# Turning the attention probabilities on VectorE, and the down projection in two 32-column tiles

**Profiler page.** One profiled execution on the slowest core, in us unless ns is written; L12 is line 12 of the kernel. 1 busy time (PEld: TensorE's weight loads), 2 busy tenths in 40 slices (PEclk: granted clock), 3 DMA queues, 4 the chain that ended last, 5 costly groups with the idle time before them and its releaser, 6 DMA issues.

```text
span 394.2 us, 14975 instructions
## 1 busy us (share of the span) xinstructions
PE 372.9 (95%) x5714; PEld 283.8 (72%) x5714; DVE 261.0 (66%) x388; ACT 282.1 (72%) x599; POOL 258.2 (65%) x290
## 2 busy tenths in 40 slices
PE   3999698999999999999999999999999999999885
PEld 3566465787787778777778778777877777777662
DVE  0565968666776777676766677677767676667411
ACT  2635574877788777887777778877778877777641
POOL 5653577777777778887776777777888776723311
PEclk9999899999999999999999999999999999999988
DMA  6649543455555545555555555455555555333311
GB/s 228 231 146 314 176 118 115 129 176 169 176 181 162 169 152 151 169 164 174 184 173 165 174 179 175 162 160 162 154 167 158 181 168 170 107 97 111 105 47 53
DMA packets 37977, 62.61 MB, mean 159 GB/s; under 512 B 8316, under 2 KB 17018, under 8 KB 37658
## 3 DMA queue, kind: packets, MB, share of 16 engines
q1 hardware_dynamic: 24810, 28.86, 25.4%
q10 hardware_dynamic: 13104, 32.85, 25.2%
HBM read 28.02 MB, written 8.50 MB: 93 GB/s over the span
## 4 chain that ended last, share of the span: by engine, by line
PE 78%; issue 9%; DVE 5%; DMA 3%; POOL 2%; ACT 1%; SPq 1%; ACTq 0%; DVEq 0%; POOLq 0%
PE ps_k L465 14%; PE ps_k L405 13%; PE ps L393 12%; PE ps_f L377 7%; PE ps_g L419 7%; PE ps_g L445 7%; PE ps_h L361 4%; PE ps_h L356 4%; PE ps_g L430 3%; PE ps_g L455 3%; DMA bk<-ct 2%; DMA cols<-columns 1%; POOL su L778 1%; PE ps_g L382 1%; POOL x L786 1%
## 5 line engine op out<-in xcount | busy, mean ns | idle before, releaser
L793 POOL TENSOR_TENSOR wk<-w3s,bc 128x512 f32<-128x512 f32 x28 | 36.1, 1288 | 66.2 <-ACT pa L594 66.2
L465 PE MATMUL ps_k<-su,wo 128*128 128x256 f32 x256 | 65.6, 399 | 1.1 <-ACT wo L631 1.1
L405 PE MATMUL ps_k<-wk,x 128*128 128x256 f32 x256 | 63.8, 392 | 2.7 <-ACT su L670 1.4
L644 ACT ACTIVATE y<-ps,cols,pa 128x256 f32<-128x256 f32 x64 | 32.7, 560 | 39.5 <-PE ps L393 39.4
L393 PE MATMUL ps<-x,w 128*128 128x256 f32 x256 | 60.7, 380 | 0.0
L405 PEld LDWEIGHTS ps_k<-wk,x 128*128 128x128 f32 x256 | 46.0, 189 | 18.1 <-issue 13.2
L465 PEld LDWEIGHTS ps_k<-su,wo 128*128 128x128 f32 x256 | 47.0, 193 | 9.7 <-ACT wo L631 1.3
L786 POOL TENSOR_TENSOR x<-x,su 128x512 f32<-128x512 f32 x32 | 34.9, 1091 | 28.3 <-ACT su L670 28.3
L766 POOL TENSOR_TENSOR x<-x,yc 128x512 f32<-128x512 f32 x32 | 41.2, 1286 | 16.4 <-DVE yc L966 16.4
L393 PEld LDWEIGHTS ps<-x,w 128*128 128x128 f32 x256 | 46.4, 190 | 6.0 <-issue 0.8
L992 DVE TENSOR_REDUCE smax<-ps_g 128x32 f32<-128x512 f32 x32 | 22.1, 691 | 33.6 <-PE ps_g L419 33.5
(11 more groups left out here) (112 smaller groups left out, 758.9 us busy)
## 6 DMA issues: line engine op xcount, KB each, us to landing
bc<-rows_dram ACTq DMA_DIRECT2D x28, 448.0 KB, 5.0
bk<-ct SPq DMA_DIRECT2D x128, 64.0 KB
vx<-vt SPq DMA_DIRECT2D x128, 64.0 KB, 1.9
bv<-vx SPq DMA_DIRECT2D x128, 64.0 KB
outT<-su ACTq DMA_DIRECT2D x32, 256.0 KB, 2.1
xin<-xT ACTq DMA_DIRECT2D x28, 256.0 KB, 2.8
su<-wdec ACTq DMA_DIRECT2D x1, 1935.0 KB, 8.4
su<-wdec ACTq DMA_DIRECT2D x1, 1920.0 KB, 9.8
```

Of the source, the lines that this page charges most:

```text
L405: mm = pe.matmul(ps_k[:, a * D:(a + 1) * D], x2[:, slot, c * S + a * P:c * S + (a + 1) * P], wk[:, par, c, :], start=(c == 0), stop=(c == ...
L465: mm = pe.matmul(ps_o[:, o * S:(o + 1) * S], wo[:, par, c, o * P:(o + 1) * P], ot[:, c * S:(c + 1) * S], start=(c == 0), stop=(c == C - 1) ...
L793: pool.tensor_tensor(wk[:, par, :, :], wks[:, :, :], bc[:, par, R_DK:R_DK + D].unsqueeze(1).to_broadcast([P, C, D]), ALU.mult).then_inc(wk ...
```

**Old kernel.**

- median of 3 runs: 395.87 us (392.73 to 402.78)
- profiled execution: 395.97 us, span 394.2 us
- granted TensorE clock, mean: 0.989 of full speed
- TensorE matmul busy: 372.9 us (95%)
- ScalarE busy: 282.1 us (72%)
- VectorE busy: 261.0 us (66%)
- GpSimd busy: 258.2 us (65%)
- share of the chain that ended last: PE 78%, issue 9%, DVE 5%, DMA 3%, POOL 2%

**Reference program.**

```python
x = x + L0(x)   # down to 64, relu, up to 256, + x; weights scaled and shifted per row
x = x + L1(x)   # 256x256 with per-row style and demodulation, clipped
# L2:
kx = modulated_linear(x, s, ...).reshape(B, N, 16, 16)
q = k = v = kx
A = softmax(einsum('bnhd,bnjd->bnhj', q, k) / sqrt(16))
out = einsum('bnhj,bnjd->bnhd', A, v).reshape(B, N, 256)
x = x + modulated_linear(out, s, ...)
# L3:
U = (mu @ W_dec + b_dec).reshape(B, 257, 30)
param = einsum('bik,kj->bij', U, V)
x = x + einsum('bsd,bde->bse', x, param[:, :-1]) + param[:, -1]
```

**Change tried.** The probabilities are turned by one 32x32-block transpose on VectorE (SBUF to SBUF, tile `pt`) in the place of four TensorE transposes. ScalarE lays them out from there one step earlier, behind its copy of the turned attention output and ahead of its DMA issues. Its scaling of `w1` moves ahead of the exponential; GpSimd makes the probabilities ahead of `x3`. Scores and weighted sum have another order of heads; the masks and the DMAs follow it, with the values going by way of DRAM. The down product is issued as two 32-column tiles, and the decoder's product has 30 columns in place of 34.

```diff
-    PB_N = PB_U + C * KP
+    PB_N = PB_U + C * K
...
             def keys_to_diagonal(b, slot):
                 after(sp, ct_ready, b)
                 after(sp, s_done, b - 2)
-                for q in range(NQ):
-                    sp.dma_start(bk[32 * q:32 * q + 32, slot, q, :], ct[32 * q:32 * q + 32, :]).then_inc(bk_in[slot], 16)
-
-
-            def values_to_rows(b, slot):
+                for q in range(2):
+                    for a in range(2):
+                        part = slice(64 * q + a, 64 * q + 64, 2)
+                        sp.dma_start(bk[part, slot, 2 * q + a, :], ct[part, :]).then_inc(bk_in[slot], 16)
+
+            def values_out(b, slot):
                 after(sp, vt_ready, b)
                 if b >= 2:
                     sp.wait_ge(bv_in[slot], quarters_count(b - 2, slot))
-                for a in range(2):
-                    for n in range(2):
-                        sp.dma_start(vx[n:P:2, slot, a * D:(a + 1) * D], vt[a:P:2, slot, n * D:(n + 1) * D]).then_inc(vx_in[slot], 16)
+                sp.dma_start(v_dram[slot], vt[:, slot, :]).then_inc(v_out[slot], 16)
 
             def values_to_diagonal(b, slot):
-                sp.wait_ge(vx_in[slot], quarters_count(b, slot))
+                sp.wait_ge(v_out[slot], pair_count(b, slot))
                 after(sp, av_done, b - 2)
-                for q in range(NQ):
-                    sp.dma_start(bv[32 * q:32 * q + 32, slot, q, :], vx[32 * q:32 * q + 32, slot, :]).then_inc(bv_in[slot], 16)
+                by_quadrant = v_dram[slot].rearrange("(q r) (c f) -> c r q f", q=NQ, c=NC)
+                for c in range(NC):
+                    sp.dma_start(bv[32 * c:32 * c + 32, slot, c, :].rearrange("r (q f) -> r q f", q=NQ), by_quadrant[c]).then_inc(bv_in[slot], 16)
...
                     after(pe, rr_ready, b3 - 1)
                 for c in range(C):
                     if has(b):
-                        mm = pe.matmul(ps_h[0:HID, 0:S], wd[:, c, :], xin[:, par, c * S:(c + 1) * S],
-                                       start=(c == 0), stop=(c == C - 1), skip_group_check=True)
+                        for n in range(HID // 32):
+                            mm = pe.matmul(ps_h[32 * n:32 * n + 32, 0:S], wd[:, c, 32 * n:32 * n + 32], xin[:, par, c * S:(c + 1) * S],
+                                           start=(c == 0), stop=(c == C - 1), skip_group_check=True)
                         if c == C - 1:
                             mm.then_inc(down_done, 1)
                     if has(b3):
-                        mm = pe.matmul(ps_h[LOWP, 0:S], pb[:, slot, PB_U + c * KP:PB_U + (c + 1) * KP], x3[:, slot, c * S:(c + 1) * S],
+                        mm = pe.matmul(ps_h[LOW, 0:S], pb[:, slot, PB_U + c * K:PB_U + (c + 1) * K], x3[:, slot, c * S:(c + 1) * S],
                                        start=(c == 0), stop=(c == C - 1), skip_group_check=True)
                         if c == C - 1:
                             mm.then_inc(r_done, 1)
...
                 after(pe, km_ready, b)
                 pe.wait_ge(bk_in[slot], quarters_count(b, slot))
                 after(pe, sd_ready, b - 1)
-                out = ps_s.rearrange("p (m q r j) -> p m r q j", q=NQ, r=2, j=H)
-                for m in range(NC):
-                    for r in range(2):
-                        for c in range(NC):
-                            g = r * 16 + c * NC + m
-                            mm = pe.matmul(out[32 * c:32 * c + 32, m, r], km[:, 2 * H * g:2 * H * (g + 1)],
-                                           bk[:, slot, :, H * g:H * g + H], start=True, stop=True, skip_group_check=True)
+                for m in range(NG // NC):
+                    for c in range(NC):
+                        g = c * (NG // NC) + m
+                        mm = pe.matmul(ps_s[32 * c:32 * c + 32, m * NQ * H:(m + 1) * NQ * H], km[:, 2 * H * g:2 * H * (g + 1)],
+                                       bk[:, slot, :, H * g:H * g + H], start=True, stop=True, skip_group_check=True)
                 mm.then_inc(s_done, 1)
-
-            def turn_probs(b):
-                after(pe, pr_ready, b)
-                if b == 0 or b >= B - 3:
-                    after(pe, y1_ready, min(b + 3, B - 1))
-                else:
-                    after(pe, ot_ready, b - 1)
-                for n in range(W // P):
-                    mm = pe.transpose(turned_probs(b)[:, n * P:(n + 1) * P], pr[:, n * P:(n + 1) * P], idn[:, :])
-                mm.then_inc(p_done, 1)
 
...
@@ -436,23 +422,19 @@
                 after(pe, am_ready, b)
                 after(pe, on_ready, b - 1)
                 after(pe, dec_turned, min(b, 1))
-                for m in range(NC):
-                    for a in range(2):
-                        for c in range(NC):
-                            g = m * 8 + c * 2 + a
-                            v = a * 16 + c * NC + m
-                            at = (m * 2 + a) * NQ * DH
-                            mm = pe.matmul(ps_a[32 * c:32 * c + 32, at:at + NQ * DH], am[:, 2 * H * g:2 * H * (g + 1)],
-                                           bv[:, slot, :, DH * v:DH * v + DH], start=True, stop=True, skip_group_check=True)
+                for m in range(NG // NQ):
+                    for q in range(NQ):
+                        g, v = m * NQ + q, q * (NG // NQ) + m
+                        mm = pe.matmul(ps_a[32 * q:32 * q + 32, m * NC * DH:(m + 1) * NC * DH], am[:, 2 * H * g:2 * H * (g + 1)],
+                                       bv[:, slot, :, DH * v:DH * v + DH], start=True, stop=True, skip_group_check=True)
                 mm.then_inc(av_done, 1)
 
             def turn(b):
                 after(pe, on_ready, b)
-                after(pe, am_ready, b)
+                after(pe, ot_ready, b - 1)
                 for c in range(C):
-                    tokens = ps_t[:, c * S:(c + 1) * S].rearrange("p (t r m) -> p r m t", t=G, r=2)
-                    for r in range(2):
-                        mm = pe.transpose(tokens[:, r], on[:, r * D + c * P:r * D + (c + 1) * P], idn[:, :])
+                    for a in range(2):
+                        mm = pe.transpose(ps_t[:, c * S + a * P:c * S + (a + 1) * P], on[:, a * D + c * P:a * D + (c + 1) * P], idn[:, :])
                 mm.then_inc(t_done, 1)
...
-                if has(i + 1):
-                    turn_probs(i + 1)
...
-                if has(i + 1):
-                    turn_probs(i + 1)
...
-            def pair_keys(b):
+            def mask_keys(b):
                 if isinstance(b, int) and b == 0:
                     act.wait_ge(su_dve, SU_PAIR)
                 after(act, ct_ready, b)
                 after(act, s_done, b - 1)
                 for x in range(2):
-                    ins = act.activation(km[:, :].rearrange("p (u x h) -> p x u h", x=2, h=H)[:, x], ct[:, :].rearrange("p (u h) -> p u h", h=H), ACT.Copy, scale=pair[:, x:x + 1])
+                    ins = act.activation(km[:, :].rearrange("p (u x h) -> p x u h", x=2, h=H)[:, x], ct[:, :].rearrange("p (u h) -> p u h", h=H), ACT.Copy, scale=odd[:, x:x + 1])
                 ins.then_inc(km_ready, 1)
...
-            def take_probs(b):
-                after(act, p_done, b)
+            def mask_probs(b):
+                after(act, pt_ready, b)
                 after(act, av_done, b - 1)
                 for x in range(2):
-                    ins = act.activation(am[:, :].rearrange("p (u x h) -> p x u h", x=2, h=H)[:, x], turned_probs(b).rearrange("p (u h) -> p u h", h=H), ACT.Copy, scale=pair[:, x:x + 1])
+                    ins = act.activation(am[:, :].rearrange("p (u x h) -> p x u h", x=2, h=H)[:, x], pt[:, :].rearrange("p (u h) -> p u h", h=H), ACT.Copy, scale=pair[:, x:x + 1])
                 ins.then_inc(am_ready, 1)
...
             def r(b, par):
                 after(act, r_done, b)
                 after(act, l3_done, b - 1)
-                act.activation(rr[LOWP, :], ps_h[LOWP, 0:S], ACT.Identity, bias=pb[LOWP, par, PB_ULAST:PB_ULAST + 1]).then_inc(rr_ready, 1)
+                if isinstance(b, int) and b == 0:
+                    act.wait_ge(zero_m, 3)
+                act.activation(rr[LOW, :], ps_h[LOW, 0:S], ACT.Identity, bias=pb[LOW, par, PB_ULAST:PB_ULAST + 1]).then_inc(rr_ready, 1)
...
-                if has(i):
-                    take_probs(i)
                 if has(i + 4):
                     relu(i + 4)
                 if has(i - 2):
                     r(i - 2, j % 2)
+                if has(i + 4):
+                    make_w1(i + 4)
                 if has(i + 1):
                     exp(i + 1)
                 if isinstance(i, int) and i == 1:
                     first_demodulation()
                 if has(i - 1) and not (isinstance(i, int) and i == B):
                     z(i - 1, (j + 1) % 2)
-                if has(i + 4):
-                    make_w1(i + 4)
                 if has(i + 2):
-                    pair_keys(i + 2)
+                    mask_keys(i + 2)
...
                 if has(i):
```

(56 more changed lines are left out.)

**Outcome.** Faster: a run takes 3.3% less time than it did.

The kernel after takes 381.40 us (median of 4 runs, 380.48 to 382.75) against 395.38 us before (median of 4): a ratio of 0.9668, 95% interval 0.9626 to 0.9709, or 14.0 us less. The profiled execution after took 381.52 us, with a span of 379.7 us and a mean granted clock of 0.979.

The account below looks back on a forecast made before the run. The prediction took TensorE to bound the steady steps, at 10.59 us each. Its sum was 395.9 - 14 (transposes) + 2 (later y and drain) - 1.5 (issue wait) = 382.4 us; likeliest 382, 8 in 10 between 374 and 393.

Parts of the forecast that it names:

- The transposes: In TensorE's chain of waits: taking out the four transposes saves 0.44 us per step, about 14 us over 32 rows.
- The tiling: Down product as two 32-column tiles beside a third: counted as nothing, since scores already ran four such tiles at once.
- What was taken back: 2 us added back to the time, for a later y, with GpSimd and the key product following, and for the drain.
- a late y: On ScalarE, the copy of 1.3 us or so ahead of y's activations, where 1.14 us idles: a few tenths later.
- the drain: At the drain VectorE's transpose is longer than TensorE's; it shares the 2 us taken back with the later y.
- The room on the other engines: The added work lies on engines with room, but not much: a transpose on VectorE, a moved copy on ScalarE.
- VectorE fill up: One more 128x512 transpose on VectorE, 1.05 us, against a wait for the scores of 1.05 us per step.
- VectorE's transpose was priced at 1.05 us: The added VectorE transpose of a 128x512 tile was put at 1.05 us by the nearest row of the profile.
- The further gain of 1.5 us: At TensorE's issue of the removed transpose group: a wait that goes away, 1.5 us less for the kernel.

**Why the prediction was right, and which of its steps were not.**

**The transposes.** The prediction took 0.44 us per step out of TensorE's chain, about 14 us over 32 rows, because TensorE bounds the steps. That held: the chain closes up behind the second layer's product, and with four transposes of a constant added to the kernel after, which nobody waits for, the step went from 10.00 to 10.44 us and the kernel from 381.4 to 389.2 us (less than 26 x 0.44 = 11.4 us over the 26 steps behind the fill, since they also lost 5.1 us less in single long steps). This is the main cause: work taken from the engine that sets the step. Of the 0.59 us by which the step fell, from 10.59 to 10.00, it is 0.44.

**The tiling.** The prediction counted nothing for the down product in two 32-column tiles, since scores already ran four at once. That step failed. The down products themselves run as fast as before, but the scores behind them, also in 32-column tiles, no longer wait: their weight loads waited for issue 12.7 us in all before and 1.3 us after. With the wide product alone put back into the kernel after the step was 10.15 us, with the narrow product alone in the kernel before 10.44 us in place of 10.59: 0.15 us per step either way. The kernel before gained nothing that can be measured by it (394.2 us against 394.4), as its fill and long steps grew. The Trainium skill, TensorEngine Tiling (Array Packing), section Key Properties, says that a change of tiling mode, not merely of tile, drains TensorE. The trace agrees: with a product more in the fourth tile, so that all four were busy, the scores' weight loads still waited only 0.3 us in all for issue.

For the whole kernel the two do not add up to the 14.0 us: the transposes added back cost 7.8 us and the wide product put back 2.8. In both kernels the long steps and the fill were shorter than in the kernel after, which hides part of what their usual steps lost.

**What was taken back.** The prediction took back 2 us for a late y (the second layer's output on ScalarE) and for the drain. The sum was about right (1.4 + 4.3 - 3.9 = 1.8 us were lost), the reasons were not. The stretch behind the last second-layer product became 3.9 us shorter. The loss is in the fill, 1.4 us, and in a few long steps of the 26 behind it, 4.3 us more than before. It is not shown that the fill's loss comes from the change: TensorE's granted clock in it was 0.87 after and 0.97 before, and with 64 TensorE records more in the setup, ahead of the same pipeline, it was 0.93 and the fill 51.6 us, less than the 52.1 of the kernel before. In the long steps TensorE waits for its own instructions, or ScalarE's issue of a DMA that begins within 0.2 us behind the start of an instruction transfer takes 1.7 to 2.0 us in place of 0.34. With those 64 records more, in one run, the long steps, counted from 0, moved from 7, 14, 15, 21, 22, 28 to 11, 12, 19, 25, 26, which shows that they hang on where the transfers fall and not on the rows or the loops.

**The room on the other engines.** The prediction saw VectorE fill up (its busy share rose from 66% to 74%) and y come a few tenths late. In a usual step y came a little over a tenth later, at no cost: it starts up to 0.2 us behind the end of the second layer's product, where before it was 0.04. But the slack of the chain from y through GpSimd to the key product shrank. Before, the sum on GpSimd that the key product waits for ended 1.25 us ahead of it (214.84 + 1.29 to 217.38, in the timeline before):

```profile
214.84 1.29 POOL L766 TENSOR_TENSOR x<-x,yc 128x512 f32<-128x512 f32 x1
...
217.38 1.99 PE L405 MATMUL ps_k<-wk,x 128*128 128x256 f32 x8
```

After, in one of the tighter steps, it ends 0.33 us ahead (199.00 + 1.28 to 200.61); the median of the 26 steps went from 1.28 to 0.58 us:

```profile
199.00 1.28 POOL L748 TENSOR_TENSOR x<-x,yc 128x512 f32<-128x512 f32 x1
...
200.61 1.99 PE L403 MATMUL ps_k<-wk,x 128*128 128x256 f32 x8
```

Two late DMA issues that delay y by 1.3 and 1.7 us therefore reach TensorE now, at 0.8 and 1.1 us. In the kernel before the same issue took 0.34 to 0.41 us in every step past the fill, so it lost nothing there. With the four transposes added to the kernel after, the slack was about 1.0 us, and one step in which y came 1.1 us late kept its usual 10.44 us. That more slack alone would bring the time back was not tried.

**Two sizes.** VectorE's transpose was priced at 1.05 us by that of the keys and takes 0.73. The further gain of 1.5 us, for a wait at the issue of the removed transposes, is a term that no run shows: the chain has no gap there in either kernel, and the weight loads of the down product now wait 0.34 us for issue in each step where they waited 0.18.

So the time, 382 predicted and 381.4 measured, is right by the mechanism of the transposes. That it is so close is luck: over the 26 steps the missed gain of the tiling, 0.15 us x 26 = 3.9 us, and the missed loss in longer steps, 4.3 us, nearly cancel.

**What to carry to other kernels.**

Where one engine's chain has no gaps, moving its work to another engine is worth what the work measured in the chain, as long as the other engines' loops stay shorter. Put groups of TensorE products of one tile shape next to each other: the one change of shape that went here, from tiles of 64 columns to tiles of 32, was worth 0.15 us a step. The other changes of shape in the step were not priced. When a step of a pipeline gains and the whole does not, list the length of every step: the gain may be there in the usual step and be given back in a few long ones.

**What the runs showed of the hardware that was not expected.**

By the totals of three kernels TensorE's instructions come in transfers of 16 KB, one more for each 256 more of its records (45, 46 and 47 transfers for 2 x 5586, 2 x 5714 and 2 x 5842 weight loads and matmuls). At some of these transfers TensorE stops, in the middle of groups that wait for nothing, and goes on 2.4 to 2.8 us after the transfer began. With two decoder matmuls more per step (four records each, weight loads and passes together) there were 38 transfers in the 26 steps behind the fill, and 11 stops over a quarter of a us ended so, 10 of them in the dense group of the weighted sum. Most second steps lost 1.2 to 3.8 us: 24.9 us in all. Behind three of the stops, of 1.7 to 2.0 us, the clock fell from 2.4 to 1.2 GHz, though not behind the longest, of 2.2 us. The number of transfers alone does not make it so dear: with the four transposes added instead there were 38 too, and the 26 steps lost 0.6 us. What the place of a transfer within the step does was not tested by itself. The Trainium skill, Runtime: NRT & Kernel Launch, section Instruction fetch mechanics, has the same 16 KiB blocks of 256 instructions and calls the cost of crossing from one to the next "mostly hidden". The traces agree on the block; on the cost they agree only in part, as those 0.6 and 24.9 us show.

A DMA issue on ScalarE's queue can be held up by such a transfer. Past the fill, eleven loads of `bc` began 0.03 to 0.21 us after the start of one, in the kernel after and in those with the wide product back, with the transposes added and with the longer setup. Nine of them took 1.67 to 1.99 us in place of 0.34; the other two, 0.03 and 0.05 us after one, took 0.35 and 0.38. Why is open.
